# Tiled attention products of a first layer on 32x32 TensorE tiles, with the queries kept in two zero-padded buffers

## What was changed

- `key_value` contracts 32 rows (2 sequences) at a time, with 64 output columns: 64 float32 matmuls in a stage on sixteen 32x32 tiles instead of 32 on eight 64x32 tiles. Its output goes to four banks, one for each row group.
- `queries` contracts 32 channels at a time with 32 output columns, once for each of the two sequences (s) of a token group: 128 float32 matmuls in a stage instead of 32. `q` is kept in two buffers, each with zeros in the columns of the other parity, so the two products add up in PSUM and no unwanted part is left.
- `mask_kv` is one VectorE instruction (512 elements on each partition) and two ScalarE ones (256 each), instead of two and four; `take_even`/`take_odd` (two and two, one after the other) become one ScalarE and one VectorE copy side by side.
- `take_q` writes its two buffers with two ScalarE instructions instead of one; GpSimd zeroes `q` once at the start.
- `key_value` waits for all four key/value tiles of its batch and, for axis 0, for the outputs of axis 1 to be taken; the transposed output of axis 1 moves to bank 1, behind the variance's use of it.

The core of the diff:

```diff
-NEAR = SEQS // HALVES
+NEAR = QUAD // SIDE
+FIRST = 4
+BLOCKS = TT * CC
+SPAN = NEAR * PAIR
...
-        q = sb("q", [P, 2, CC, TOKENS])
-        kv = [sb(f"kv{axis}", [P, HALVES, TT, CC, NEAR, 2, PAIR]) for axis in range(2)]
-        o_even = sb("o_even", [P, HALVES, TT * CC, FOUR])
+        q = sb("q", [P, 2, NEAR, CC, TOKENS])
+        kv = [sb(f"kv{axis}", [P, QUADS * BLOCKS, SPAN]) for axis in range(2)]
+        o_cols = sb("o_cols", [P, CC, TOKENS])
...
+        near_banks = [ctx.enter_context(nc.psum_tensor(f"bank{i}", [P, 512], FP32)) for i in range(2)]
+        tiled = ctx.enter_context(nc.psum_tensor("tiled", [P, PAIRS, 512], FP32))
+        far_banks = [ctx.enter_context(nc.psum_tensor(f"bank{i}", [P, 512], FP32)) for i in (6, 7)]
+        bank = near_banks + [tiled[:, g, :] for g in range(PAIRS)] + far_banks
...
+        tiled_parts = tiled[:, :, :].rearrange("p g (m i a) -> p (g m) i a", m=BLOCKS, i=2)
+        kv_part, o_part = tiled_parts[:, :, 0, :], tiled_parts[:, :, 1, 0:PAIR]
+        ot_bank = [bank[1], bank[3]]
...
-                act.activation(q[:, 1 - i, :, :].rearrange("p c n -> p (c n)"), q_bank[i][:, :], ACT.Copy, scale=scale).then_inc(q_taken, 1)
+                for s in range(NEAR):
+                    last = act.activation(q[:, 1 - i, s, :, :].rearrange("p c (a s e) -> p (c a) s e", s=NEAR, e=SIDE)[:, :, s, :],
+                                          q_bank[i][:, :].rearrange("p (a s e) -> p a s e", s=NEAR, e=SIDE)[:, :, s, :], ACT.Copy, scale=scale)
+                last.then_inc(q_taken, 1)
 
             def mask_kv(b, axis):
 
                 act.wait_ge(kv_ready, 2 * b + 2 - axis)
-                for head in range(FOUR // HEAD):
-                    own = slice(head % 2 * HEAD, (head % 2 + 1) * HEAD)
-                    last = act.activation(kv[axis][:, 1, :, :, :, head // 2, own].rearrange("p t c s e -> p (t c s) e"),
-                                          kv_bank[1][:, :].rearrange("p (a e) -> p a e", e=PAIR)[:, :, own], ACT.Copy,
-                                          scale=head_scale[:, head:head + 1])
+                for head in range(PAIR // HEAD):
+                    own = slice(head * HEAD, (head + 1) * HEAD)
+                    last = act.activation(kv[axis][:, 2 * BLOCKS:, :].rearrange("p m (s e) -> p m s e", s=NEAR)[:, :, :, own],
+                                          kv_part[:, 2 * BLOCKS:, :].rearrange("p m (s e) -> p m s e", s=NEAR)[:, :, :, own],
+                                          ACT.Copy, scale=head_scale[:, head:head + 1])
                 last.then_inc(kv_masked_act, 1)
 
-            def take_even(b, axis):
+            def take_o(b, axis):
 
                 act.wait_ge(o_ready, 2 * b + 2 - axis)
-                for r in range(HALVES):
-                    src = qkv_bank[r][:, :].rearrange("p (m s a) -> p m s a", m=TT * CC, s=2)
-                    act.activation(o_even[:, r, :, :], src[:, :, 0, :], ACT.Copy, scale=parity[:, 0:1]).then_inc(o_even_done, 1)
+                act.activation(o_tok[:, axis, :, :].rearrange("p t (c g a) -> p g (t c) a", c=CC, g=PAIRS)[:, 0:2],
+                               o_part[:, 0:2 * BLOCKS, :].rearrange("p (g m) a -> p g m a", m=BLOCKS), ACT.Copy).then_inc(o_done_act, 1)
 
...
-                for pair in range(2):
-                    last = dve.tensor_tensor(kv[axis][:, 0, :, :, :, pair, :].rearrange("p t c s e -> p (t c s) e"),
-                                             kv_bank[0][:, :].rearrange("p (a e) -> p a e", e=PAIR),
-                                             block_mask[:, pair * PAIR:(pair + 1) * PAIR].unsqueeze(1).broadcast_to([P, TT * CC * NEAR, PAIR]),
-                                             ALU.mult)
-                last.then_inc(kv_masked, 1)
-
-            def take_odd(b, axis):
-
-                for r in range(HALVES):
-                    dve.wait_ge(o_even_done, 4 * b + 2 * (1 - axis) + r + 1)
-                    src = qkv_bank[r][:, :].rearrange("p (m s a) -> p m s a", m=TT * CC, s=2)
-                    last = dve.scalar_tensor_tensor(
-                        o_tok[:, axis, :, :].rearrange("p t (c h a) -> p (t c) h a", c=CC, h=HALVES)[:, :, r, :],
-                        src[:, :, 1, :], parity[:, 1:2], o_even[:, r, :, :], ALU.mult, ALU.add)
-                last.then_inc(o_done, 1)
+                dve.tensor_tensor(kv[axis][:, 0:2 * BLOCKS, :], kv_part[:, 0:2 * BLOCKS, :],
+                                  block_mask[:, :].unsqueeze(1).broadcast_to([P, 2 * BLOCKS, SPAN]), ALU.mult
+                                  ).then_inc(kv_masked, 1)
+
+            def take_o(b, axis):
+
+                dve.wait_ge(o_ready, 2 * b + 2 - axis)
+                dve.tensor_copy(o_tok[:, axis, :, :].rearrange("p t (c g a) -> p g (t c) a", c=CC, g=PAIRS)[:, 2:4],
+                                o_part[:, 2 * BLOCKS:, :].rearrange("p (g m) a -> p g m a", m=BLOCKS)).then_inc(o_done, 1)
 
...
             def key_value(b, axis):
 
-                pe.wait_ge(kv_taken, TILES * b + TT * (2 - axis))
+                pe.wait_ge(kv_taken, TILES * (b + 1))
+                if axis == 0:
+                    pe.wait_ge(o_done, 2 * b + 1)
+                    pe.wait_ge(o_done_act, 2 * b + 1)
                 pe.wait_ge(v_placed[axis], 16 * SEQS * (b + 1))
                 carry()
                 for t in range(TT):
                     for c in range(CC):
-                        for r in range(HALVES):
-                            rows = slice(FOUR * r, FOUR * (r + 1))
-                            first = (t * CC + c) * P
+                        m = t * CC + c
+                        for g in range(QUADS):
+                            rows = slice(g * QUAD, (g + 1) * QUAD)
                             for pair in range(PAIRS):
                                 channels = slice(c * P + pair * PAIR, c * P + (pair + 1) * PAIR)
-                                last = pe.matmul(kv_bank[r][pair * PAIR:(pair + 1) * PAIR, first:first + P],
+                                last = pe.matmul(kv_part[pair * PAIR:(pair + 1) * PAIR, g * BLOCKS + m, :],
                                                  k_v[rows, axis, t, 0, channels], v_wide[rows, axis, t, :, channels], start=True, stop=True)
                 last.then_inc(kv_ready, 1)
 
@@ -1033,26 +1039,26 @@
                 pe.wait_ge(kv_masked, 2 * b + 2 - axis)
                 pe.wait_ge(kv_masked_act, 2 * b + 2 - axis)
                 pe.wait_ge(q_taken, 2 * b + 2 - axis)
-                if axis == 1:
-                    pe.wait_ge(kv_taken, TILES * (b + 1))
-                else:
-                    pe.wait_ge(o_done, 2 * b + 1)
                 carry()
                 for t in range(TT):
                     for c in range(CC):
-                        for r in range(HALVES):
-                            rows = slice(FOUR * r, FOUR * (r + 1))
-                            to = (t * CC + c) * 2 * FOUR
-                            for quad in range(QUADS):
-                                first = t * P + quad * QUAD
-                                pair = 2 * (quad % 2)
-                                last = pe.matmul(qkv_bank[r][quad * QUAD:(quad + 1) * QUAD, to:to + 2 * FOUR],
-                                                 q[rows, axis, c, first:first + QUAD],
-                                                 kv[axis][rows, quad // 2, t, c, pair:pair + 2, :, :], start=True, stop=True)
+                        m = t * CC + c
+                        for s in range(NEAR):
+                            for g in range(PAIRS):
+                                rows = slice(g * PAIR, (g + 1) * PAIR)
+                                for quad in range(QUADS):
+                                    first = t * P + quad * QUAD
+                                    last = pe.matmul(o_part[quad * QUAD:(quad + 1) * QUAD, g * BLOCKS + m, :],
+                                                     q[rows, axis, s, c, first:first + QUAD],
+                                                     kv[axis][rows, quad * BLOCKS + m, s * PAIR:(s + 1) * PAIR],
+                                                     start=(s == 0), stop=(s == NEAR - 1))
                 last.then_inc(o_ready, 1)
 
             def transpose_output(b, axis, banks=ot_bank):
                 pe.wait_ge(o_done, 2 * b + 2 - axis)
+                pe.wait_ge(o_done_act, 2 * b + 2 - axis)
+                if axis == 1 and banks is ot_bank:
+                    pe.wait_ge(var_ready[0], b + 2)
...
```

More of the change, by code:

```diff
@@ L75, in build @@
         pi = sb("pi", [P, 4])
-        par_i = sb("par_i", [P, 1], INT32)
-        head_scale = sb("head_scale", [P, FOUR // HEAD])
+        head_scale = sb("head_scale", [P, PAIR // HEAD])
         head_i = sb("head_i", [P, 1], INT32)
         head_f = sb("head_f", [P, 1])
-        parity = sb("parity", [P, 2])
         ident = sb("ident", [P, P])
         group_avg = sb("group_avg", [P, P])
-        block_mask = sb("block_mask", [P, FOUR])
```

(57 more changed lines are left out.)

## The program it belongs to

```python
x = x + L0(gn(x)); x = x + L1(gn(x))
# L0, for each axis; a sequence is one row or one column of 16 tokens
q, k, v = split(xs @ w_qkv)                      # 256 -> 3 * 256
dots = einsum('bhie,bhje->bhij', q, k) * 256 ** -0.5
out = einsum('bhij,bhje->bhie', dots, v) @ w_out # no softmax between the two
```

## Where the time went without the edit

| what | value |
|---|---|
| median time | 241.47 us |
| span of the profiled execution (no separate time of it is listed; the nearest are the 3 runs) | 239.5 us (runs: 240.19 to 243.38 us) |
| TensorE matmuls (PE) busy | 226.2 us, 94%, 3336 instructions |
| TensorE weight loads (PEld) busy | 195.3 us, 82%, 3336 instructions |
| VectorE (DVE) busy | 163.4 us, 68% |
| ScalarE (ACT) busy | 130.6 us, 55% |
| GpSimd (POOL) busy | 70.3 us, 29% |

### Its profile

One profiled execution on the slowest core, in us unless ns is written; L12 is line 12 of the kernel. 1 busy time (PEld: TensorE's weight loads), 2 busy tenths in 40 slices (PEclk: granted clock), 3 DMA queues, 4 the chain that ended last, 5 costly groups with the idle time before them and its releaser, 6 DMA issues.

```text
span 239.5 us, 8332 instructions
## 1 busy us (share of the span) xinstructions
PE 226.2 (94%) x3336; PEld 195.3 (82%) x3336; DVE 163.4 (68%) x494; ACT 130.6 (55%) x321; POOL 70.3 (29%) x102
## 2 busy tenths in 40 slices
PE   7899999999999999999999999999999999995784
PEld 6557989787988898888988898889888988794772
DVE  5897665587757784687558775778478746677573
ACT  2557433466735665565646773666465565664341
POOL 6400240304343164315422343316431642102100
PEclk9999679999999999999999999999999999999599
DMA  6962100230022400250024101330123002400002
GB/s 212 358 153 51 43 3 7 57 93 28 0 41 49 135 0 20 52 148 0 5 50 120 44 0 40 57 122 0 26 51 99 0 11 50 117 3 0 3 0 88
DMA packets 16030, 13.97 MB, mean 58 GB/s; under 512 B 3600, under 2 KB 15504, under 8 KB 16016
## 3 DMA queue, kind: packets, MB, share of 16 engines
q1 hardware_dynamic: 14480, 11.88, 19.5%
q10 hardware_dynamic: 1536, 1.90, 2.5%
HBM read 7.47 MB, written 2.10 MB: 40 GB/s over the span
## 4 chain that ended last, share of the span: by engine, by line
PE 79%; DVE 8%; issue 4%; ACT 2%; SPq 2%; POOL 1%; DMA 1%; POOLq 0%; DVEq 0%
PE bank L947 46%; PE bank L1049 8%; PE bank L1238 4%; PE bank L1027 4%; PE bank L1058 3%; DVE kv L636 3%; PE bank L954 2%; SPq L246 2%; PE bank L981 1%; PE bank L986 1%; PE bank L1127 1%; PE bank L1405 1%; DMA v_wide<-k_v 1%; PE bank L1103 1%; PE bank L1147 1%
## 5 line engine op out<-in xcount | busy, mean ns | idle before, releaser
L304 POOL TENSOR_TENSOR rstd<-var_eps,minus_half 128x2 f32<-128x2 f32 x16 | 11.3, 706 | 89.4 <-DVE var_eps L619 89.4
L381 ACT ACTIVATE k_v<-bank 128x512 f32<-128x512 f32 x32 | 19.0, 598 | 33.5 <-PE bank L947 30.2
L392 ACT ACTIVATE kv<-bank,head_scale 128x256 f32<-128x256 f32 x64 | 25.1, 479 | 4.9 <-PE bank L1027 4.9
L295 POOL TENSOR_TENSOR xt_lo<-xn,xn_hi 128x256 fp32r<-128x256 f32 x14 | 18.6, 1343 | 19.9 <-DVE xn_hi L628 19.9
L373 ACT ACTIVATE xn<-bank,nbias,rstd 128x256 f32<-128x256 f32 x28 | 14.3, 563 | 16.2 <-DVE nbias L624 16.0
L636 DVE TENSOR_TENSOR kv<-bank,block_mask 128x512 f32<-128x512 f32 x32 | 20.6, 684 | 2.1 <-PE bank L1027 2.0
L1049 PE MATMUL bank<-kv,q 64*32 64x128 f32 x1024 | 19.6, 282 | 1.7 <-DVE kv L636 1.1
L1027 PE MATMUL bank<-v_wide,k_v 64*32 64x128 f32 x1024 | 18.6, 273 | 1.0 <-issue 0.6
L1049 PEld LDWEIGHTS bank<-kv,q 64*32 64x32 f32 x1024 | 15.1, 108 | 4.7 <-issue 4.7
L598 DVE BATCH_NORM_STATS2 moments<-bank 128x6 f32<-128x256 f32 x32 | 12.2, 422 | 9.7 <-PE bank L954 7.7
L402 ACT ACTIVATE o_even<-bank,parity 128x256 f32<-128x256 f32 x32 | 13.5, 476 | 9.1 <-PE bank L1049 9.0
(11 more groups left out here) (233 smaller groups left out, 691.5 us busy)
## 6 DMA issues: line engine op xcount, KB each, us to landing
v_wide<-k_v SPq DMA_DIRECT2D x122, 32.0 KB, 2.0
x_res<-in_x_dram SPq DMA_DIRECT2D x8, 256.0 KB, 3.0
x_in<-in_x_dram SPq DMA_DIRECT2D x7, 256.0 KB, 3.2
out_dram<-y_out SPq DMA_DIRECT2D x7, 256.0 KB, 2.9
wqkv_in<-in_L_conv_w_qkv_dram SPq DMA_DIRECT2D x2, 384.0 KB, 6.3
wqkv_in<-in_L_conv_w_qkv_dram ACTq DMA_DIRECT2D x2, 384.0 KB, 7.7
wl<-in_L_conv_Wk_dram ACTq DMA_DIRECT2D x1, 256.0 KB, 3.5
wl<-in_L_conv_Wq_dram SPq DMA_DIRECT2D x1, 256.0 KB, 4.1
```

The lines of the kernel that those rows point to most:

```text
L295: pool.tensor_tensor(xt_lo[:, c, :].rearrange("p (w h) -> p w h", w=SIDE), by_axis(xn[0][:, c, :], 0), by_axis(xn_hi[0][:, c, :].bitcast(F ...
L381: act.activation(k_v[:, axis, t, :, :].rearrange("p i d -> p (i d)"), src[:, :], ACT.Copy).then_inc(kv_taken, 1)
L392: last = act.activation(kv[axis][:, 1, :, :, :, head // 2, own].rearrange("p t c s e -> p (t c s) e"), kv_bank[1][:, :].rearrange("p (a e) ...
```

## On the chip

Change in run time: +66.6%.

After the change the kernel takes 403.51 us (median of 4 runs, 401.91 to 405.2), before it 242.3 us on the same chip (median of 4 runs): a ratio of 1.666, 95% interval 1.655 to 1.677. A few executions of a kernel are slower than its others, and the ratios here leave those out.

A forecast was written before the change was run, and what follows sets the result against it. The prediction took TensorE to bound the kernel: sixteen query stages add 16 us, less 2 to 3 us from waits, a sum of +13.5 us. It forecast 255 us, range 241 to 269.

The forecast's parts named there:

- TensorE bounds the loop, 25.49 of 25.7 us busy; lighter masks and copies give back at most 2 to 3 us.: Loop iteration: TensorE idles only 0.2 us, so lighter masking and copies save about 2 us; waits give back 2 to 3.
- Before, a stage is limited by its eight tiles, one start per 14 ns; sixteen tiles lift that.: Tiled stages before: 64 MATMULs at 14 ns make 0.9 us plus a tail; sixteen half-width tiles remove that limit.
- The start pace of 7.5 ns remains for whole stages: 0.96 us for key/value, 1.92 us for queries.: Tiled stages after: 128 key/value MATMULs take 0.96 us, 256 query MATMULs 1.92 us in place of 0.9.
- The same pace where code is held: The 7.5 ns start pace: no change worth naming per key/value stage, 1.0 us more per query stage, +16 us for sixteen.
- The strongest other side, faster at 234 us with 4 ns a pair: Tiled stages: pairs every 4 ns, key/value 0.5 us, query 1.0 us, kernel about 234 us; faster by over 2%: 0.12.

## Review

### Why the prediction was wrong

The main cause of the 161 us is that TensorE's instructions no longer stay on hand through the loop. The change makes one iteration's MATMULs and weight loads grow from 848 to 1,872 instructions, at 64 bytes each from 54 to 120 KB, and the body is then fetched anew in each iteration: 72 packets of 16 KB, ten in each iteration, where the kernel before moved 10 in all and none in its loop after the first pass. In the tiled stages each packet feeds 1.5 us of work and the next comes 4.0 us after the one before it. With the old 64x32 tiles and everything else as before, but the matmuls cut into as many pieces, the kernel took 407.8 us: the whole effect without the new tiles. And with the change's tiles, banks and waits, but its tiled stages written as inner loops that execute as many matmuls from far less code, an iteration took 33.98 us and not 50.90, with no packet in the loop after the first pass.

- **TensorE bounds the loop, 25.49 of 25.7 us busy; lighter masks and copies give back at most 2 to 3 us.** Right for the kernel before. The change took 15.4 us of busy time off VectorE and 15.7 off ScalarE. With both tiled stages cut in two on the old tiles, and with half of the query matmuls left out of the new form, the numbers of matmuls are equal, and the kernels took 264.1 and 263.2 us. That fits a small gain, but doesn't measure it, as the query matmuls also have half as many columns in the second.
- **Before, a stage is limited by its eight tiles, one start per 14 ns; sixteen tiles lift that.** The pace did fall, to 9 to 11 ns in stages whose code was held, but sixteen tiles were not what did it. With the old eight tiles and 64 columns in place of 128 the starts came 10 to 11 ns apart too, and 2,048 key/value MATMULs of 64 columns kept TensorE busy for 26.1 us on either kind of tile.
- **The start pace of 7.5 ns remains for whole stages: 0.96 us for key/value, 1.92 us for queries.** This step failed. The pace came from the first eight MATMULs of a stage whose code was already there, and was multiplied by 256 as if code were always there. Whether it was had not been asked, though it could be read: 10 instruction packets for the whole kernel, and none of them between its 105th and 205th us, meant that the loop ran from kept code, and the change more than doubled that code. In the changed kernel a query stage took 8.5 us (from 210.4 to 218.9), about 31 ns for each MATMUL when one packet of 128 MATMULs comes every 4.0 us.
- **The same pace where code is held** was a little low too: 128 key/value MATMULs took 1.5 to 1.6 us with their tail, where 64 had taken 1.15; the forecast had no change there. With 128 query MATMULs taking 1.3 us, 256 would take about 2.4 us, an estimate. Against 1.15 us before that makes 16 x (1.3 + 0.4) = 27 us, where 16 were forecast. So by this estimate a kernel whose code is held would take some 267 us (242 and 27, less the 2 to 3 given back), slower as forecast and inside the range.
- **The strongest other side, faster at 234 us with 4 ns a pair**, did not come; no stage went below 8 ns from one MATMUL to the next.

The forecast had the direction right for a small part of the reason: by the estimate above the number of matmuls makes 27 of the 161 us, and the rest came from a wait and a clock that it had no term for.

Code costs wherever it runs for the first time. With both tiled stages of the kernel before cut in two, five of the six passes of the loop cost 1.3 us more each, without a packet. The first pass cost 7.0 us more, the first batch 5.2 and the last batch 2.9, together 15 of the 22 us lost.

The clock is the second part. TensorE was granted full clock through the loop before; after, the granted clock is 0.77 over an iteration, that is, it alternates between 2.4 and 1.2 GHz, and falls after the stretches with idle gaps. Twelve matmuls that took 1.63 us at full clock took 3.00 us then. With the same number of matmuls executed from inner loops, the clock was 0.95 over the iteration of 33.98 us. How the 161 us divide between waiting and half clock was not separated by a run: the trace gives 85.0 us of more idle and 78.6 us of more busy time. An estimate for one iteration: over two of them (50.6 and 50.5 us) TensorE was busy for 36.8 us on average and idle for 13.8, against 25.5 and 0.2 before. The extra matmuls are worth 2 x (1.3 + 0.4) = 3.4 us at the pace of held stages, which leaves some 8 us for the half clock and 13.6 for waiting. Where exactly between 87 and 120 KB the limit lies stays open, and so does why the iteration fetches ten packets when its MATMULs and weight loads fill a little over seven; two of the ten come close together at its end, between 155.0 and 156.6 us.

The Trainium skill, page "Runtime: NRT & Kernel Launch", section "Instruction fetch mechanics", gives TensorE an instruction memory of 128 KiB, 2048 instructions, refilled in blocks of 256. The bursts of exactly 128 MATMULs with 128 weight loads agree with the block, and the held body of 1,360 instructions agrees with the size. But the body of 1,872 MATMULs and weight loads, which was fetched again, is under 2048 too, so the size alone doesn't tell where the limit lies, and the measurement decides. The same section calls the cost of a block's boundary mostly hidden; here 1.5 us of tiled work is followed by 2.5 us of waiting, and the measurement decides there too.

### What to carry to other kernels

Before matmuls are cut smaller, count the instructions in the loop body and read the instruction queue of the profile: few packets mean that the loop runs from kept code. Here 87 KB (1,360 MATMULs and weight loads) stayed and 120 KB (1,872) did not, and the kernels took 264 and 404 us. Small tiled matmuls use up code far faster than it arrives: a packet holds 128 of them, which take 1.5 us, and the next comes 4.0 us after it. Large ones start 0.14 us apart (twelve in 1.63 us), so a packet of them would last some 17 us, an estimate. Where the array is the only full engine, fewer and larger matmuls beat lighter work on engines that have room: cutting the key/value matmuls alone in two made the kernel take 249.2 us, 2.9% more.

### What the runs showed of the hardware

- In stages whose code is fetched as it runs, packets of 16,384 bytes fed TensorE 3.5 to 4.0 us apart (bursts at 213.47 and 217.47 us in the changed kernel; at 214.37 and 217.82 us with the old tiles and as many matmuls).
- The transfer is the smaller part of that: 72 packets took 1.3% of the time of sixteen DMA engines over 403 us, some 1.2 us each, an estimate. What fills the rest isn't shown.
- A missing packet shows as idle "issue" before TensorE, up to 4.1 us at once, and not as a DMA wait.
- Float32 MATMULs on tiles, each with its own weight load, started 14 ns apart with 128 columns (eight tiles), 10 to 11 ns with 64 (eight tiles or sixteen) and 9 ns with 32 (sixteen tiles), at full clock and with their code held.
- An inner loop of four turns in each of four stages lengthened an iteration from 25.7 to 29.2 us.
